# Six SAGE rounds of a graph network: segment sums by scans and scatters, or by one-hot products on transposed features

### What does this kernel compute?

```python
dst = jnp.minimum((100000 * uniform((50000,)) ** 2.0).astype(jnp.int32), 99999)   # then sorted
# block 0: two rounds of this, with relu after each; block 1: four rounds without the norm
def _sage_conv(x, src, dst, W_l, b_l, W_r, n_nodes):
    agg = jax.ops.segment_sum(x[src], dst, num_segments=n_nodes)
    cnt = jax.ops.segment_sum(jnp.ones((src.shape[0],), x.dtype), dst, num_segments=n_nodes)
    mean = agg / jnp.maximum(cnt, 1.0)[:, None]
    out = mean @ W_l + b_l + x @ W_r
    norm = jnp.linalg.norm(out, axis=-1, keepdims=True)
    return out / jnp.maximum(norm, 1e-12)
...
x = _layernorm(x + _L0_gnn_ref(x, ...))   # SAGE, two normed rounds
x = _layernorm(x + _L1_gnn_ref(x, ...))   # SAGE, four rounds
x = _layernorm(x + _L2_gnn_ref(x, ...))   # attention (GAT): softmax over a node's edges
x = _layernorm(x + _L3_gnn_ref(x, ...))   # transformer convolution (TR), batch norm
```

### Which lines change?

Rounds 0 to 5 are written anew; GAT, TR and the output pass keep their code. Features are kept transposed (128 features on partitions, 512 nodes along), as "cols" tables in DRAM. For rounds 1 to 5 the round before also stores y = h @ W_l as rows, and gathers read y; round 0 gathers x and applies W_l to the sums. The edges are in 391 blocks of 128. A *visit* is one block with one group of 512 nodes: VectorE scales the gathered rows by one over the count and builds a 128 x 512 one-hot of destinations, and one f32 matmul adds their product to the group's bank. There are 586 visits in a round of 196 groups. GpSimd only gathers, into a ring of 32 blocks. agg in DRAM is used by the soft rounds alone. Sums over features and the spreading of per-node factors become matmuls. The keep table, 128 copies of 50 KB, is loaded for the soft rounds only; its room holds the ring and the new tiles before.

```diff
+        def visits(eng, i, m, visit):          # TensorE and VectorE, once a group
+            g = group_of(i, m)
...
+            packed = eng.value_load(place, min_val=0, max_val=LASTB * 512 + 511)
+            lo, count = packed >> 9, packed & 511
...
+            visit(g, block_of(lo), f"C{m % 2}", True)
+            pairs = count >> 1
+            with eng.If(pairs > 0):
+                with eng.Fori(0, pairs) as n:
+                    visit(g, block_of(lo + (2 * n + 1)), "A", False)
+                    visit(g, block_of(lo + (2 * n + 2)), "B", False)
+            with eng.If((count & 1) > 0):
+                visit(g, block_of(lo + count), f"D{m % 2}", False)
...
+                def visit(g, b, name, first):          # VectorE
+                    dve.wait_ge(block_ready, r * EB + b + 1)
+                    dve.wait_ge(used, r * VISITS + b + g + 1)
+                    slot = (b + r * EB) & (RING - 1)
+                    scaled = dve.tensor_scalar(held[name], ring[:, bass.ds(slot, 1), :].rearrange("p o f -> p (o f)"),
+                                               column(inv_tab, b), None, ALU.mult)
+                    if not first:
+                        scaled.then_inc(released, 1)
+                    dve.tensor_scalar(pick[name], iota_node[:], column(dst_tab, b), column(group_off, g),
+                                      ALU.subtract, ALU.is_equal).then_inc(staged, 1)
...
+                    def visit(g, b, name, first):      # TensorE
+                        pe.wait_ge(staged, r * VISITS + b + g + 1)
+                        pe.matmul(bank[:], held[name], pick[name], start=first, stop=False, skip_group_check=True).then_inc(used, 1)
...
+                def aggregated(i, m):
...
+                    visits(pe, i, m, visit_into(bank))
+                    if r == R_X:
+                        pe.matmul(bank[:, 0:1], no_row[:], no_row[:, 0:1], start=False, stop=True,
+                                  skip_group_check=True).then_inc(side_mm[0], 1)
+                    else:
+                        pe.wait_ge(group_in[m % 4], group_in.at(r, turn(i, m, 4) + 1))
+                        pe.matmul(bank[:], w_r[r][:], hin[m % 4], start=False, stop=True, skip_group_check=True).then_inc(o_mm[0], 1)
...
+                def next_rows(i, m):
...
+                    for j in range(RPP):
+                        last = pe.matmul(bank[:, j * P:(j + 1) * P], h_cols[m % 2][:, j * P:(j + 1) * P], weight[:],
+                                         start=True, stop=True, skip_group_check=True)
+                    last.then_inc(y_mm[0], 1)
...
+                def step(i, k):                        # TensorE, once a group
+                    if r in two_norm and running(i, k - S_LAG[r]):
+                        square_sums(i, k - S_LAG[r])       # 4 matmuls, 1 column each
+                    if r in two_ln and running(i, k - C_LAG[r]):
+                        centred(i, k - C_LAG[r])           # 1 of 512 columns
+                    if running(i, k):
+                        aggregated(i, k)                   # the visits, then 1 of 512
+                    if r == R_X and running(i, k + 1):
+                        x_columns(i, k + 1)                # 4 of 128
+                    if r in two_norm and running(i, k - S_LAG[r]):
+                        unit_spread(i, k - S_LAG[r])       # 4 of 128
+                    if r == R_X and running(i, k - 1):
+                        both_products(i, k - 1)            # 2 of 512
+                    if r in two_ln and running(i, k - C_LAG[r]):
+                        variances(i, k - C_LAG[r])         # 4 of 1 column
+                    if r in two_ln and running(i, k - T_LAG[r]):
+                        scale_spread(i, k - T_LAG[r])      # 4 of 128
+                    if running(i, k - Y_LAG[r]):
+                        next_rows(i, k - Y_LAG[r])         # 4 of 128
...
-                def scatters(q, r=r):                  # no longer in rounds 0 to 5
```

More of the change, by code:

```diff
@@ L62, in at @@
         before = len([x for x in self.rounds if x < r]) * self.per_round
-        return (n + before) * self.step + (self.step == 1)
+        value = (n + before) * self.step + (self.step == 1)
+        return max(value, 0) if isinstance(value, int) else value
 def gnn_kernel(nc, io, out):
@@ L117, in gnn_kernel @@
     soft_rounds = [R_GAT, R_TR]
[L118 to L125, removed]
+    all_edges = soft_rounds
+    all_dense = soft_rounds
+    all_store = soft_rounds + [R_OUT]
+    tails = {k: [r for r in soft_rounds if ROUNDS[r][1] == k] for k in ("gat", "tr")}
+    t1_rounds = tails["gat"]
+    ln_rounds = sorted(tails["gat"] + [R_OUT])
+    res_rounds = tails["gat"]
+    NL = len(sage_rounds)
+    R_X, R_NLN, R_RLN = 0, 1, 5
+    y_table = [x_in] + [rows_dram[("y_odd", "y_even")[r % 2]] for r in range(1, NL)] + [node_b]
+    h_source = [None, cols_dram["h_even"], cols_dram["n_cols"], cols_dram["h_even"], cols_dram["h_odd"], cols_dram["h_even"]]
+    h_target = [cols_dram["h_even"], cols_dram["n_cols"], cols_dram["h_even"], cols_dram["h_odd"], cols_dram["h_even"], None]
+    res_source = {R_NLN: cols_dram["x_cols"], R_RLN: cols_dram["n_cols"]}
+    two_norm = [R_X, R_NLN]
+    two_ln = [R_NLN, R_RLN]
     with ExitStack() as ctx:
@@ L174, in gnn_kernel @@
         scale_bc, offset_bc = sb("scale_bc", [P, P]), sb("offset_bc", [P, P])
+        dst_tab = sb("dst_tab", [P, EB])
+        group_off, iota_node = sb("group_off", [P, GROUPS]), sb("iota_node", [P, GROUP])
+        iota_int = sb("iota_int", [P, GROUP], I32)
+        visit_tab = sb("visit_tab", [1, GROUPS], I32)
+        ends_row, limit, limit_i = sb("ends_row", [1, GROUPS + 1]), sb("limit", [P, 2]), sb("limit_i", [P, 1], I32)
+        below = sb("below", [P, 2])
+        centre, one_col, mean_col, eps_col = sb("centre", [P, P]), sb("one_col", [P, 1]), sb("mean_col", [P, 1]), sb("eps_col", [P, 1])
+        no_row = sb("no_row", [1, P])
+        one_row = sb("one_row", [1, P])
+        bias_col = sb("bias_col", [P, NL])
+        near_idx = [sb(f"near_idx{k}", [P, 2 * CPB], I32) for k in range(4)]
+        node_small = sb2("node_small", [P, 6, RPP])
         bn_stat = sb("bn_stat", [P, 2 * (UNITS + 1), 6])
@@ L256, in gnn_kernel, with in_ring, as_cols @@
         st6, mv = sb2("st6", [P, RPP, 6]), sb2("mv", [P, RPP, 2])
+        ring_at = [0]
+        def in_ring(shape):
+            count = 1
+            for size in shape:
+                count *= size
+            at = ring_at[0]
+            ring_at[0] += 4 * count
+            assert ring_at[0] <= EPAD
+            t = keep[:, at:at + 4 * count].bitcast(F32)
+            return t.rearrange("p (a b) -> p a b", a=shape[0]) if len(shape) == 2 else t
+        ring = in_ring([RING, P])
+        pick = {k: in_ring([GROUP]) for k in ("A", "B", "C0", "C1", "D0", "D1")}
+        held = {k: in_ring([P]) for k in ("A", "B", "C0", "C1", "D0", "D1")}
+        squares = [in_ring([GROUP]) for k in range(2)]
+        summed = [in_ring([GROUP]) for k in range(2)]
+        h_cols = [in_ring([GROUP]) for k in range(2)]
+        y_out = [in_ring([RPP, P]) for k in range(2)]
+        squares2 = in_ring([GROUP])
+        def as_cols(t):
+            return t[:].rearrange("p j f -> p (j f)")
+        hin = [as_cols(t) for t in (*h_in, *agg_in)]
+        x_rows = [*res_in, *h_t]
+        res_cols = [as_cols(t) for t in res_in]
+        relu_cols = [as_cols(t) for t in total]
+        centred_cols = [as_cols(t) for t in h_t]
+        agg_cols = [as_cols(t) for t in t2]
+        unit_cols = [as_cols(t) for t in t2]
         pe_bank = [ctx.enter_context(nc.psum_tensor(f"edge_bank{k}", [P, BLOCK], F32)) for k in range(4)]
@@ L356, in unit_rows, with running, stepped, turn @@
             return t[0:UNITS * UNIT].rearrange("(u h p j) f -> u h p (j f)", h=2, p=P, j=RPP)
+        def running(i, m):
+            return not isinstance(i, int) or 0 <= 4 * i + m < GROUPS
+        def stepped(eng, step, ahead, behind):
+            first, last = -(-behind // 4), GROUPS // 4 - -(-ahead // 4)
+            for i in range(last - GROUPS // 4, first):
+                for k in range(4):
+                    step(i, k)
+            with eng.Fori(first, last) as i:
+                for k in range(4):
+                    step(i, k)
+            for i in range(last, GROUPS // 4 + first):
+                for k in range(4):
+                    step(i, k)
+        def turn(i, m, slots):
+            return i * (4 // slots) + m // slots
+        def group_of(i, m):
+            return 4 * i + m
+        def visits(eng, i, m, visit):
+            g = group_of(i, m)
+            place = visit_tab[0:1, g:g + 1] if isinstance(g, int) else visit_tab[0:1, bass.ds(g, 1)]
+            packed = eng.value_load(place, min_val=0, max_val=LASTB * 512 + 511)
+            lo, count = packed >> 9, packed & 511
+            def block_of(b):
```

(125 more changed lines are left out.)

489 lines of the change are left out of this document (378 added, 111 removed).

### Where does the old version spend its time?

How to read it: one execution, slowest core, us unless ns; L and a number is a source line. 1 busy time by engine, 2 the same in 40 slices (tenths; PEclk the granted TensorE clock), 3 DMA queues, 4 the chain that set the end, 5 groups by cost and what they waited for, 6 DMA issues and landing times. The chain is left out here.

```text
span 14590.5 us, 222289 instructions
## 1 busy us (share of the span) xinstructions
PE 8624.6 (59%) x39191; PEld 6010.8 (41%) x39290; DVE 7865.2 (54%) x24729; ACT 5098.1 (35%) x12366; POOL 7448.1 (51%) x7460
## 2 busy tenths in 40 slices
PE   2775357544443575566566466444444458888855
PEld 1232245434333454455455355333333324444544
DVE  2775346546664222232222367788888855555567
ACT  0000023244443233233233255455555532222267
POOL 0547676574323775775775765333333347655400
PEclk9986577766665687587677677665555567888766
DMA  7000146534442465365366367433333322334467
GB/s 292 1 3 2 49 146 216 163 129 156 154 154 95 131 226 179 124 224 191 114 211 213 111 225 253 159 112 112 112 109 110 112 74 77 104 118 131 133 221 232
DMA packets 1168750, 2071.12 MB, mean 142 GB/s; under 512 B 283745, under 2 KB 292466, under 8 KB 1155794
## 3 DMA queue, kind: packets, MB, share of 16 engines
q1 hardware_dynamic: 662400, 1128.29, 24.6%
q10 hardware_dynamic: 267958, 563.32, 9.9%
q0 software_dynamic: 238336, 378.92, 9.0%
HBM read 1358.91 MB, written 772.63 MB: 146 GB/s over the span
## 5 line engine op out<-in xcount | busy, mean ns | idle before, releaser
L611 POOL DMA_INDIRECT agg<-y_rows,s_idx x3136 | 3233.8, 1031 | 2515.3 <-DVE s_idx L1341 1463.9
L858 PE MATMUL o_bank<-w_r,h_t 128*128 128x128 f32 x12544 | 2513.6, 362 | 0.0
L858 PEld LDWEIGHTS o_bank<-w_r,h_t 128*128 128x128 f32 x12544 | 2136.7, 257 | 512.3 <-issue 511.6
L855 PE MATMUL o_bank<-b_parts,ones_parts 3*128 3x512 bf16 (+1 forms) x1568 | 757.2, 483 | 2364.1 <-ACT h_t L1009 1522.3
L1503 DVE TENSOR_TENSOR total<-o_bank,agg_in 128x512 f32<-128x512 f32 (+1 forms) x1568 | 1048.9, 687 | 1871.8 <-DMA agg_in<-agg 1692.5
L602 POOL DMA_INDIRECT gath<-node_a,g_idx x1176 | 1126.1, 958 | 1368.4 <-DVE g_idx L1335 680.0
L936 ACT ACTIVATE y_rows<-edge_bank,inv 128x128 f32<-128x128 f32 x2352 | 671.6, 369 | 2307.7 <-DMA agg<-y_rows,s_idx 1467.8
L767 PE MATMUL edge_bank<-w_l,run 128*128 128x128 f32 x4704 | 892.7, 353 | 853.5 <-DVE run L1353 852.7
L1009 ACT ACTIVATE h_t<-ht_bank 128x512 f32<-128x512 f32 (+1 forms) x1568 | 860.8, 591 | 1505.6 <-PE ht_bank L849 1184.8
L855 PEld LDWEIGHTS o_bank<-b_parts,ones_parts 3*128 3x128 bf16 (+1 forms) x1568 | 148.1, 94 | 2706.8 <-ACT h_t L1009 1734.4
L602 POOL DMA_INDIRECT gath<-node_x,g_idx x784 | 780.5, 996 | 866.8 <-PE edge_bank L801 355.4
(11 more groups left out here) (243 smaller groups left out, 15552.6 us busy)
## 6 DMA issues: line engine op xcount, KB each, us to landing
agg_in<-agg SPq DMA_DIRECT2D x1560, 256.0 KB
node_a<-h_out ACTq DMA_DIRECT2D x780, 256.0 KB
h_in<-node_a SPq DMA_DIRECT2D x780, 256.0 KB
node_x<-h_out ACTq DMA_DIRECT2D x390, 256.0 KB
h_in<-node_x SPq DMA_DIRECT2D x390, 256.0 KB
node_b<-h_out ACTq DMA_DIRECT2D x390, 256.0 KB
h_in<-node_b SPq DMA_DIRECT2D x390, 256.0 KB
agg<-zeros ACTq DMA_DIRECT2D x96, 1024.0 KB
```

Source lines behind the costliest of these rows:

```text
L611: pool.indirect_dma_start(agg[order(r)], bass.IndirectOffsetOnAxis(s_idx[q][:, k:k + 1], 0), y_rows[q][:, k, :], None, bounds_check=N - 1, ...
L855: pe.matmul(o_bank[s][0:p, :], ones_parts[:, 0:p], b_parts[:, r, :].unsqueeze(1).to_broadcast([3, RPP, P]), start=True, stop=False, skip_g ...
L858: last = pe.matmul(o_bank[s][0:p, j * P:(j + 1) * P], h_t[s][:, j, 0:p], w_r[r][:], start=False, stop=j == RPP - 1, skip_group_check=True)
```

### What were the times without the change?

| | |
|---|---|
| time, median of 3 runs | 14565.52 us (14555.16 to 14620.6) |
| profiled execution: its own time | 14592.24 us |
| profiled execution: span | 14590.5 us |
| busy: PE, PEld, DVE | 8624.6, 6010.8, 7865.2 us (59%, 41%, 54%) |
| busy: ACT, POOL | 5098.1, 7448.1 us (35%, 51%) |
| TensorE clock granted, mean | 0.712 of full |
| moved by DMA | 2071.12 MB, mean 142 GB/s |

### What did the forecast say?

GpSimd was taken to bound the SAGE rounds before, TensorE after the change beyond each round's dense start. Six rounds summing to 6850 us lose 670 us: 14565 - 670, about 13,900 us, range 12,900 to 15,300.

### What happened to the run time?

The edit cost 3.5% of the run time.

The kernel after takes 15076.83 us, median of 8 runs (15060.06 to 15081.98), against 14560.34 us for 8 runs of the kernel before: a ratio of 1.0348, with a 95% interval of 1.0335 to 1.0361. It is slower by 0.5 ms; 13,900 us had been predicted. All of it lies in the six rounds that were rewritten.

A forecast was written before the change was run, and what follows sets the result against it.

The forecast's parts named there:

- GpSimd bound the rounds before, and stopped doing so: SAGE rounds: 784 indirect DMAs, 1.0 ms a round, bound first; 392 gathers, 0.5 ms, would then pace only the first groups.
- The price of a matmul: TensorE in the SAGE rounds: 0.66 us per 512-column f32 matmul, 0.165 per 128-column one, 0.15 per one-column one.
- the sum: Six SAGE rounds after the change: 3 x 900 + 1390 + 1500 + 1260 = 6850 us, a loss of 670 us.
- The clock: TensorE in the new SAGE rounds: a clock between middling and high, as it is busier than before.
- Branches and hand-over: Each group of the SAGE rounds: reading the visit count and branching cost about 1.2 us.
- the groups with many edges at the start of a round: First 16 or so groups of a round, destinations dense: gathers set the pace, about 145 us, somewhat longer where groups do more.
- VectorE stays behind TensorE: Later groups of the SAGE rounds: VectorE needs 0.32 + 0.49 us a visit, some 2 us a group, less than TensorE.
- the 7.52 that the prediction had bracketed: Six SAGE rounds of the kernel before: from about 1640 to 9160 us, some 7520 us, 1250 each.
- The way to the other side: SAGE rounds: hand-over adds 1.5 us a group, middling clock 0.5; rounds grow 2350 us, to about 16,200; slower had chance 0.23.

### Why was the prediction wrong?

**The main cause.** The kernel got slower because the new SAGE rounds give TensorE more f32 work than halving GpSimd's queue saves. By the spacing of its instructions that work is 7.12 ms at the full clock, and the waits around it 1.03 ms, 8.15 ms in all, where the six rounds had taken 7.64 ms. A visit is one block of 128 edges with one group of 512 nodes, and costs TensorE one f32 matmul of 512 columns. With the visits' matmuls cut to half their columns (1.5 ms less work) the kernel took 14,406 us, with the norm helpers done once a group instead of four times (1.03 ms less) 14,493 us, both below the 14,560 us of the kernel before; with half a product more per visit it took 16,100 us.

**GpSimd bound the rounds before, and stopped doing so.** The rows agree, though no run made GpSimd cheaper in the kernel before. Its 784 indirect DMAs kept it busy for 761 us of the 1121 us of round 3, and another 224 us of issue lay between them; after, it is busy for 395 us of 950, and VectorE waits for gathers for only 131 us in rounds 2 to 4 together. Those three rounds did gain, 524 us together.

**The price of a matmul.** This is the step that failed. The prediction divided TensorE's busy time by the records of a line and called it one matmul: 148.3/196 = 0.76 us for 512 columns, from a line of the TR round, and 1.16/8 = 0.145 us for 128, from a SAGE round. But the first line belongs to 98 edge blocks of 512 edges, with one such matmul in each, so a matmul was about 1.51 us at the clock of the time, and the eight records of the second were four matmuls. An f32 matmul leaves two records and two weight loads: in the kernel after 3920 of 128 columns left 7840. The count could have been read off before: 98 blocks, 196 records. The measured prices at the full clock are 0.86 us for 512 columns, 0.22 us for 128 and 0.22 us for one column, against 0.66, 0.165 and 0.15 us in the sum. With the prediction's prices the same list of matmuls is 5280 x 0.66 + 8624 x 0.165 + 3136 x 0.15 = 5.38 ms; it was 7.12 ms, 1.74 ms more.

The Trainium skill, "FP8 and Floating Point Precision", section "TensorE Precision Notes", says that true FP32 takes four passes through the array, and the Trainium skill, "VectorE: DVE Perf Modes", section "The TRN2 errata — SBUF-src ops pay a fixed extra latency per instruction", gives 215 ns for a matmul with 512 columns. An estimate from these two pages is 4 x 215 = 860 ns; the trace agrees in the time, with 0.86 us from start to start, and shows it as two records.

**The clock.** The prediction took a TensorE clock between a middling and a high one. It was granted in full, 0.99 to 1.00 in every rewritten round, where it had been 0.65 to 0.77 before, with TensorE busy 4.4 of 7.6 ms then and 7.7 of 8.1 ms now. This error went the other way and hid part of the first: twice the predicted prices would have been 10.8 ms of work. When the visits became bf16, TensorE had pauses again, 597 us busy of 819 in round 3, and that round's clock was 0.92.

**Branches and hand-over.** 1.2 us a group for reading the count and branching, 1.41 ms in all, and some 0.06 ms for the groups with many edges at the start of a round, were in the sum, 1.47 ms. All waits together, the 8.15 ms less the 7.12 ms of work, were 1.03 ms. Why less than the sum had, no run shows. So the sum of 6.85 ms missed the 8.15 ms by + 1.74 - 0.44 = 1.30 ms.

**VectorE stays behind TensorE.** Right for the kernel after, but closely. Making its one-hots half as wide took 0.135 us from every visit, 0.47 ms, and returned 0.17 ms. What stands right behind TensorE is not the length of VectorE's instructions: with half the columns on TensorE, rounds 2 to 4 stopped at 829 to 840 us, with bf16 visits at 819 to 826, and with half the one-hot on top of half the columns at 815 to 827. In that last kernel VectorE's visits in rounds 2 to 4 waited 762 us for TensorE to finish an earlier visit, 168 us for gathers, and 413 us for nothing that the profile shows ("issue"), beside 1104 us of instructions, of 2463 us in all. So the limit of about 0.82 ms a round looks like the hand-over between the two engines, where VectorE may be at most two visits ahead of TensorE; no run made that exchange deeper or took the branches and register waits away, and how the limit splits between them is open.

**Where it was lost.** The six rounds before took 7.64 ms and not the 7.52 that the prediction had bracketed, which is small beside the rest. The prediction gave 900 us to each of rounds 2 to 4, and 1390, 1500 and 1260 us to rounds 0, 1 and 5. The first three took 952, 950 and 954 us. That is near it by luck: the prediction's prices give 645 us of matmuls and leave 255 us for the rest, and it was 847 us of matmuls and 105 us of waits. The others took 1709, 1871 and 1712 us, against 1177, 1781 and 1307 before. In transposed form every sum over features and every spreading of a per-node factor is a set of four f32 matmuls, 0.89 us a set even where it makes one column. Rounds 2 to 4, which have none, gained. Round 5 has 1364 us of TensorE work and took 1712: in its timeline VectorE does the residual sum and the scaling of a finished group before it turns to the next group's visits, 1.05 us of issue follow, and TensorE stands for 0.97 us until the first one-hot is there. No run changed that order.

**The way to the other side** that the prediction named, hand-over on top of a middling clock, ending at 16,200 us, had the wrong mechanism: the clock was full, and the waits were less than the sum already held. The measured 15,077 us lies inside the range of 12,900 to 15,300, at its far end and on the other side of no change, to which 0.23 had been given. It lies inside by luck: with matmuls at twice the predicted prices and the waits as predicted, the six rounds would have taken 12.2 ms and not 8.15.

### What carries over to other kernels?

Before a record's time is used as a price, count the records against what the loop must issue: in f32 a matmul here left two, a transpose one. Work that moves from a DMA queue to f32 matmuls has to be priced by start-to-start spacing at the clock that the busier engine will get, and f32 matmuls of one column cost as much here as those of 128 (0.89 us for four of either). A change that wins in the plain rounds and loses in those with norms can be split along that line: price each kind of round by itself.

### What was not expected of the hardware?

- Four f32 matmuls of one column took 0.89 us, four of 128 columns 0.89 us, and one of 512 columns 0.86 us; four transposes of 128 x 128 f32, one record each, took 0.39 us (in round 0's timeline, from the first of their weight loads at 2705.14 to the next line's at 2705.53).
- VectorE's f32 one-hot with two per-partition scalars took 553 ns for 512 columns and 418 ns for 256, so half the width saved a quarter; storing it as bf16 changed nothing (552 ns).
- Taking 0.135 us from each of a round's 586 visits on VectorE, 79 us, moved a round by 13 to 17 us, with TensorE's part whole and with it halved alike.
